# Last batch of a graph-network kernel: three score units by ScalarE and GpSimd, softmax by row maxima, last rows split five to three

**Trace summary.** The page is one execution under the profiler, slowest core; times in us unless marked ns, Lnnn a source line. Parts: engine busy times, 40 slices in busy tenths (PEclk is TensorE's granted clock), DMA queues, the critical chain, the costliest instruction groups (busy, mean ns, idle before and its releaser), DMA issues.

```text
span 678.1 us, 14796 instructions
## 1 busy us (share of the span) xinstructions
PE 660.4 (97%) x4820; PEld 626.1 (92%) x4820; DVE 441.3 (65%) x1354; ACT 343.2 (51%) x816; POOL 390.3 (58%) x443
## 2 busy tenths in 40 slices
PE   8999999999999999999999999999999999999991
PEld 8899989999899988999899998999989999899980
DVE  4736765767647677477665676666765767646476
ACT  5924583346734376263852638425583346713343
POOL 4895678417863288534875257832678417834303
PEclk9999999999999999999999999999999999999996
DMA  8528217253262613526153361625517244322332
GB/s 309 173 89 286 62 43 251 89 172 132 95 217 77 231 63 124 186 77 233 61 170 139 108 237 50 199 95 161 202 41 258 86 158 138 93 93 88 101 115 72
DMA packets 59434, 94.46 MB, mean 139 GB/s; under 512 B 5392, under 2 KB 21904, under 8 KB 59408
## 3 DMA queue, kind: packets, MB, share of 16 engines
q1 hardware_dynamic: 58992, 93.87, 41.7%
q10 hardware_dynamic: 416, 0.27, 0.1%
HBM read 85.72 MB, written 8.39 MB: 139 GB/s over the span
## 4 chain that ended last, share of the span: by engine, by line
PE 95%; ACT 2%; DVE 1%; DMA 1%; issue 1%; POOL 0%; SPq 0%; DVEq 0%; POOLq 0%
PE hop L1001 9%; PE hop L1003 9%; PE hop L1002 9%; PE hop L1080 9%; PE hop L1079 9%; PE hop L1081 8%; PE gen L1001 8%; PE gen L1003 8%; PE gen L1002 7%; PE misc L1001 2%; PE misc L1003 2%; PE misc L1002 2%; PE si_b L1193 2%; PE si_b L1194 2%; PE hop L1193 2%; PE hop L1194 2%
## 5 line engine op out<-in xcount | busy, mean ns | idle before, releaser
L398 POOL TENSOR_TENSOR a_lo<-m_unit,a_hi 128x512 fp32r<-128x512 f32 x128 | 164.0, 1297 | 32.0 <-ACT a_hi L546 20.8
L1001 PE MATMUL hop<-z_cat,a_hi 128*128 128x256 f32 x512 | 144.8, 283 | 0.0
L1003 PE MATMUL hop<-z_cat,a_lo 128*128 128x256 f32 x512 | 144.1, 281 | 0.0
L1002 PE MATMUL hop<-z_cat,a_hi 128*128 128x256 f32 x512 | 144.0, 281 | 0.0
L1080 PE MATMUL hop<-y_cat,a_hi 128*128 128x258 f32 x480 | 136.0, 283 | 0.0
L1079 PE MATMUL hop<-y_cat,a_hi 128*128 128x258 f32 x480 | 135.8, 283 | 0.0
L1081 PE MATMUL hop<-y_cat,a_lo 128*128 128x258 f32 x480 | 134.3, 280 | 0.0
L486 POOL TENSOR_TENSOR xn<-xw,xn 128x256 f32<-128x256 f32 x64 | 47.3, 739 | 95.0 <-ACT xw L650 95.0
L1001 PEld LDWEIGHTS hop<-z_cat,a_hi 128*128 128x128 f32 x512 | 96.4, 188 | 0.0
L1002 PEld LDWEIGHTS hop<-z_cat,a_hi 128*128 128x128 f32 x512 | 96.4, 188 | 0.0
L1003 PEld LDWEIGHTS hop<-z_cat,a_lo 128*128 128x128 f32 x512 | 96.4, 188 | 0.0
(11 more groups left out here) (185 smaller groups left out, 1480.2 us busy)
## 6 DMA issues: line engine op xcount, KB each, us to landing
m_unit<-adjT_dram SPq DMA_DIRECT2D x128, 256.0 KB, 4.9
stage<-adj_dram SPq DMA_DIRECT2D x128, 256.0 KB, 4.3
stage<-xT_dram SPq DMA_DIRECT2D x32, 256.0 KB, 3.8
xn<-x_dram SPq DMA_DIRECT2D x16, 512.0 KB, 4.6
out_dram<-v_sb SPq DMA_DIRECT2D x14, 512.0 KB, 3.3
out_dram<-v_sb SPq DMA_DIRECT2D x3, 256.0 KB, 2.1
xw<-Wk_dram SPq DMA_DIRECT2D x1, 512.0 KB, 6.3
xn<-bk_dram SPq DMA_DIRECT2D x1, 384.0 KB, 8.3
```

The source lines that it names most:

```text
L398: TT(a_lo[:, jt, cols], m_unit[:, u % MR, :], a_hi[:, jt, cols].bitcast(F32), ALU.subtract)\
L1001: mm(o, l_hi, r_hi, start=first, stop=False)
L1002: mm(o, l_hi, r_lo, start=False, stop=False)
L1003: return mm(o, l_lo, r_hi, start=False, stop=last)
```

**Starting point.**

| what | value |
|---|---|
| time, median of 3 (lowest to highest) | 678.93 us (678.67 to 679.37) |
| the profiled execution: own time, span | 679.86 us, 678.1 us |
| granted TensorE clock, mean | 0.991 |
| busy: PE, DVE, ACT, POOL | 97%, 65%, 51%, 58% |
| chain that ended last: PE, ACT, DVE, DMA | 95%, 2%, 1%, 1% |
| POOL, the four adds of the last rows (line 473) | 667.53 to 670.31 us |
| DMA rate in the full slices after 675 us | 381 to 385 GB/s |

**Computes.**

```python
# first layer: attention-weighted adjacency, two hops; then a residual and a layernorm
x = layernorm(x + L0(x, adj, ...))
# second layer
qk = einsum('bnd,ed->bne', x, W_qk)
q, k = split(qk, 2)                       # 64 columns each
v = einsum('bnd,ed->bne', x, W_v)
scores = einsum('bnd,bmd->bnm', q, k) / 8
w = sum(scores * adj, axis=-1)            # one number for each node
w = softmax(w, axis=nodes)
x = layernorm(x + w * v)
```

**Patch.** It acts on the last batch alone (its slots without a batch in front), but for the scale 1/8 of the scores, which now goes into every drain, and the maximum's sign.

- Units 4, 7 and 10 of the 16 are copied out of PSUM by ScalarE, multiplied by the adjacency on GpSimd, and summed by ScalarE. VectorE drains the other 13. The adjacency of units 8 to 15 is loaded into `m_unit`, not into the places of units 0 to 7.
- TensorE does v tiles 6 and 7 after all scores, not between them.
- The exponentials are taken against each partition's own maximum; a factor for each partition (`row_f`) brings them to the common maximum, in the total and in the weights.
- ScalarE and GpSimd form rows of tiles 0 to 4 (before: 0 to 3), VectorE those of 5 to 7. VectorE normalises tiles 5, 6, 7, then 0, 1, 2; ScalarE tiles 3 and 4. Stores: 5 to 7, 0 and 1, 2 (SyncE's queue), and 3 and 4 (ScalarE's).

```diff
+        ACT_ROWS = 5
+        ACT_TILES, DVE_TILES = slice(0, ACT_ROWS), slice(ACT_ROWS, NT)
+        DRAIN_ACT = (4, 7, 10)
+        DRAIN_DVE = tuple(u for u in range(SU) if u not in DRAIN_ACT)
...
+            def load_adj_last(g, v):
+
+                sp.wait_ge(a_lo_done, nth(g, UNITS, UNITS))
+                sp.dma_start(m_unit[:, v - SR, :],
+                             adj[g].rearrange("(n p) j -> p n j", p=P)[:, v - NT, HALF:2 * HALF])\
+                    .then_inc(s_adja[v - SR], 16)
...
                 if tail and not back:
-                    for n in range(TPH):
+                    for n in range(ACT_ROWS):
                         pool.wait_ge(pv_last, n + 1)
                         TT(xn[:, n, :], v_sb[:, n, :], xn[:, n, :], ALU.add).then_inc(y2_pool, 1)
-                    last_scale(t, 1, 1)
-                    last_scale(t, 0, 2)
+                    last_scale(t, DVE_TILES, 1)
+                    last_scale(t, ACT_TILES, 2)
+                    pool.wait_ge(last_mean, 1)
+                    TT(shift[:, 3:5], n_mean[:, 3:5], rstd[:, 3:5], ALU.mult).then_inc(shift2_done, 1)
...
+                if back and not front:
+                    for k, u in enumerate(DRAIN_ACT):
+                        pool.wait_ge(drain_copied, k + 1)
+                        wait_drain_adj(pool, g, u)
+                        TT(xw[:, k, :], xw[:, k, :], drain_adj(u), ALU.mult).then_inc(drain_times, 1)
...
+            def drain_copy(g, k):
+                u = DRAIN_ACT[k]
+                act.wait_ge(s_done, nth(g, SU, u + 1))
+                nc.scalar.mul(xw[:, k, :], score[u % 4][:, :], SCALE).then_inc(drain_copied, 1)
+
+            def drain_sum(k):
+                h, it = divmod(DRAIN_ACT[k], NT)
+                act.wait_ge(drain_times, k + 1)
+                nc.scalar.activation(xw[:, k, :], xw[:, k, :], ACT.Identity, accum_out=w_part[:, it, h:h + 1])\
+                    .then_inc(drain_summed, 1)
...
                     if tail and it == 1:
+                        act.wait_ge(wmax_done, nth(t, 1, 1))
+                        nc.scalar.activation(e_col[:, :], w_col[:, :], ACT.Exp, bias=n_row[:, :],
+                                             accum_out=e_sum[:, :]).then_inc(p_exp_done, 1)
                         act.wait_ge(nmax_done, nth(t, 1, 1))
-                        nc.scalar.activation(e_col[:, :], w_col[:, :], ACT.Exp, bias=n_max[:, :], scale=SCALE,
-                                             accum_out=e_sum[:, :]).then_inc(p_exp_done, 1)
+                        nc.scalar.activation(row_f[:, :], n_row[:, :], ACT.Exp, bias=n_max[:, :], scale=-1.0)\
+                            .then_inc(row_f_done, 1)
...
                     v_copy(g, front, tail, 3)
+                    v_copy(g, front, tail, 4)
+                    drain_copy(g, 0)
+                    drain_copy(g, 1)
+                    drain_sum(0)
+                    drain_copy(g, 2)
+                    drain_sum(1)
+                    drain_sum(2)
+                    return
...
+                last_moments(t, DVE_TILES, 1, NT - ACT_ROWS)
+                for n in range(ACT_ROWS):
                     dve.wait_ge(y2_pool, n + 1)
                     V.bn_stats(stats[:, n, :], xn[:, n, :]).then_inc(stats2_done, 1)
-                last_moments(t, 0, 2)
-                dve.wait_ge(shift2_done, nth(t, 2, 2))
-                for n in (2, 3):
-                    V.tensor_scalar(v_sb[:, n, :], xn[:, n, :], rstd[:, n:n + 1], shift[:, n:n + 1],
-                                    ALU.mult, ALU.add).then_inc(last_dve, 1)
+                last_moments(t, ACT_TILES, 2, NT)
+                V.tensor_scalar(n_mean[:, 3:5], mv[:, 3:5, 0], -1.0, None, ALU.mult).then_inc(last_mean, 1)
+                dve.wait_ge(rstd2_done, nth(t, 2, 1))
+                for n in range(ACT_ROWS, NT):
+                    last_normalise(n)
+                dve.wait_ge(rstd2_done, nth(t, 2, 2))
+                for n in range(3):
+                    last_normalise(n)
...
-                        V.tensor_reduce(g_max[:, :], p_max, AX_X, ALU.max).then_inc(gmax_done, 1)
-                        dve.wait_ge(gmax_done, nth(t, 1, 1))
-                        V.tensor_scalar(n_max[:, :], g_max[:, :], -SCALE, None, ALU.mult).then_inc(nmax_done, 1)
+                        V.tensor_reduce(n_max[:, :], p_max, AX_X, ALU.min).then_inc(nmax_done, 1)
...
-                    score_unit(g, front, 4)
-                    score_unit(g, front, 5)
+                    for u in range(TPH, SU):
+                        score_unit(g, front, u)
                     v_tile(g, front, 6)
-                    score_unit(g, front, 6)
-                    score_unit(g, front, 7)
                     v_tile(g, front, 7)
-                    for u in range(NT, SU):
-                        score_unit(g, front, u)
```

More of the change, by code:

```diff
@@ L83, in bass_gnn_pair @@
         ones = sb("ones", [P, P])
-        neg_half = sb("neg_half", [P, TPH])
+        neg_half = sb("neg_half", [P, NT])
         vec_cols = sb("vec_cols", [P, 3 * DC + 1])
@@ L100, in bass_gnn_pair @@
         w_col = sb("w_col", [P, NT])
-        w_max = sb("w_max", [P, 1])
-        g_max = sb("g_max", [P, 1])
+        n_row = sb("n_row", [P, 1])
         n_max = sb("n_max", [P, 1])
+        row_f = sb("row_f", [P, 1])
         e_col = sb("e_col", [P, NT])
@@ L165, in bass_gnn_pair @@
         last_dve = sem("last_dve")
+        last_mean = sem("last_mean")
         pv_last = sem("pv_last")
         y2_pool = sem("y2_pool")
+        drain_copied = sem("drain_copied")
+        drain_times = sem("drain_times")
+        drain_summed = sem("drain_summed")
         s_const = sem("s_const")
@@ L205, in bass_gnn_pair @@
         p_exp_done = sem("p_exp_done")
+        row_f_done = sem("row_f_done")
         out_done = sem("out_done")
@@ L224, in bass_gnn_pair @@
         wmax_done = sem("wmax_done")
-        gmax_done = sem("gmax_done")
         nmax_done = sem("nmax_done")
@@ L246, in nth, with drain_adj, wait_drain_adj @@
             return batch * per_batch + c
+        def drain_adj(u):
+            return stage[:, u, :] if u < SR else m_unit[:, u - SR, :]
+        def wait_drain_adj(eng, g, u):
+            if u < SR:
+                eng.wait_ge(s_adjs[u], nth(g, 16 * (SU // SR), 16))
+            else:
+                eng.wait_ge(s_adja[u - SR], nth(g + 1, 16, 16))
         def has_prior(batch):
@@ L338, in slot @@
                     rows = out[t].rearrange("(n p) d -> p n d", p=P)
[L339 to L343, removed]
+                    for n_done, tiles in ((3, DVE_TILES), (5, slice(0, 2)), (6, slice(2, 3))):
+                        sp.wait_ge(last_dve, n_done)
+                        sp.dma_start(rows[:, tiles, :], v_sb[:, tiles, :]).then_inc(s_last, 16)
                     return
@@ L374, in slot @@
                     for v in range(SR, SU):
-                        load_adj_s(g, front, v)
+                        if front:
+                            load_adj_s(g, front, v)
+                        else:
+                            load_adj_last(g, v)
             run_slots(sp, slot)
@@ L413, in norm_scale @@
                 pool.wait_ge(var, nth(b, 2, h + 1))
-                TT(rstd[:, half], var_e[:, half], neg_half[:, :], ALU.pow).then_inc(rs, 1)
+                TT(rstd[:, half], var_e[:, half], neg_half[:, 0:TPH], ALU.pow).then_inc(rs, 1)
                 pool.wait_ge(rs, nth(b, 2, h + 1))
@@ L424, in pair_scale, with last_scale @@
                 TT(shift[:, pair], n_mean[:, pair], rstd[:, pair], ALU.mult).then_inc(shift_done, 1)
-            def last_scale(t, h, k):
-                half = slice(TPH * h, TPH * h + TPH)
+            def last_scale(t, tiles, k):
                 pool.wait_ge(var2_done, nth(t, 2, k))
-                TT(rstd[:, half], var_e[:, half], neg_half[:, :], ALU.pow).then_inc(rstd2_done, 1)
+                TT(rstd[:, tiles], var_e[:, tiles], neg_half[:, tiles], ALU.pow).then_inc(rstd2_done, 1)
                 pool.wait_ge(rstd2_done, nth(t, 2, k))
-                TT(shift[:, half], n_mean[:, half], rstd[:, half], ALU.mult).then_inc(shift2_done, 1)
             def bias_sum():
@@ L556, in last_rows @@
                 act.wait_ge(p_done, nth(t, 1, 1))
-                for n in range(TPH):
+                for n in range(ACT_ROWS):
                     nc.scalar.mul(v_sb[:, n, :], v_sb[:, n, :], p_col[:, n:n + 1]).then_inc(pv_last, 1)
[L559 to L565, removed]
+                act.wait_ge(shift2_done, nth(t, 2, 1))
+                for n in (3, 4):
+                    nc.scalar.activation(v_sb[:, n, :], xn[:, n, :], ACT.Identity, bias=shift[:, n:n + 1],
+                                         scale=rstd[:, n:n + 1]).then_inc(out_done, 1)
+                act.wait_ge(out_done, nth(t, NT, 2))
+                act.dma_start(out[t].rearrange("(n p) d -> p n d", p=P)[:, 3:5, :], v_sb[:, 3:5, :])\
                     .then_inc(s_last, 16)
@@ L691, in slot @@
```

(76 more changed lines are left out.)

**Predicted.** The prediction took VectorE to bound the last batch's score units, with nothing overlapping after them. Drain 1.9, softmax 0.35 and last rows 0.05 sum to 2.3 us, giving 676.6 us, range 675.8 to 677.6.

**After the run.** About level: a run takes 0.22% less time than it did.

| what | before | after |
|---|---|---|
| time, median of 22 (lowest to highest) | 679.34 us (678.67 to 680.01) | 677.77 us (677.03 to 679.72) |
| ratio after / before | | 0.9978, 95% interval 0.9971 to 0.9984 |
| the profiled execution: own time, span | 679.86 us, 678.1 us | 677.45 us, 675.7 us |
| granted TensorE clock, mean | 0.991 | 0.992 |

Of the difference 0.79 us is there already in the first batch (VectorE's `n_mean` starts at 73.53 us before and at 72.74 after), and it is no larger where the last batch's q and k begin (644.23 and 643.44 us). So the end is read in stretches, each with a start of its own.

A forecast was written before the change was run, and what follows sets the result against it.

The forecast's parts named there:

- the last rows: Last batch's end, rows split five to three: ScalarE's store about 7.9 us after the weights, not 8.2; credit 0.05 us.
- the drain of the scores: Last batch's score units: three of twelve leave VectorE, v tiles 6 and 7 come last; end 1.9 us earlier.
- The fear for it: Drain: GpSimd's three multiplies hold VectorE off its memory, 3.9 us come back, kernel at 680.5 us; chance of slower 0.04.
- The softmax: Last batch, between maximum and total: negation (0.15 us plus hand-over) and accumulator read leave the path, about 0.35 us.

**Why the prediction missed, and what of it held.**

The forecast was 676.6 us, in a range of 675.8 to 677.6; the kernel took 677.77 us. The main cause of the gain is the one forecast, and the step that failed is the last rows, which were to gain 0.05 us and lost 0.41.

**The main cause of the gain, as forecast: the drain of the scores.** The prediction said that VectorE bounds the score units of the last batch, partly by its work and partly by waiting for scores that TensorE made behind v tiles, and that three units less and v tiles 6 and 7 last would end it 1.9 us earlier. Measured from ScalarE's copy of v tile 3 to the row sums: 1.83 us, 9.15 to 7.32 us. It takes both parts. With v tiles 6 and 7 last but all units on VectorE the stretch was 8.32 us, twelve units without a gap; with the three units moved but the v tiles between the scores it was 8.75 us, because VectorE then waited 2.58 us for scores. With both, VectorE still ends the drain, 1.35 us after TensorE's last score (661.57 and 660.22 us). The change also loads the adjacency of units 8 to 15 to a place of its own, ahead of the drain. Every kernel tried keeps that, so what it is worth stays open; in the kernel before, the last of these loads landed about 1.1 us before VectorE began its unit.

**The fear for it: not seen there.** I named as the way to a slower kernel that GpSimd's three multiplies could hold VectorE off its memory. GpSimd multiplied for 3.89 us in the drain, and VectorE's units stayed 0.61 us apart where scores were ready. VectorE's multiply takes one operand from PSUM and one from SBUF. By the Trainium skill, "SBUF — State Buffer", section "Who interferes with whom", a VectorE instruction with at most one SBUF input and outside the two-port modes does not contend with GpSimd; the trace agrees, with 0.61 us.

**The step that failed: the last rows.** The prediction gave the new split of the rows, five tiles for ScalarE and GpSimd and three for VectorE, 0.05 us of gain, with ScalarE's store issued 7.9 us after the first row instruction. It was issued after 8.54 us, and the rows, from that instruction to the end, became 0.41 us longer (11.15 to 11.56 us). With the old split put back and the rest of the change kept they took 11.10 us, so the loss is the split's. Within it, one instruction is the cause: VectorE's addition of epsilon to the variances of tiles 5 to 7, three numbers in a partition. The prediction has no term for a wait there. It took 0.75 us, because GpSimd was adding; it ended 0.02 us after GpSimd's fourth add. With that add held back the same instruction took 0.17 us. With ScalarE doing it, and GpSimd's adds as in the change, the store was issued after 8.03 us and the rows took 11.06 us, so having the instruction with its wait on VectorE cost 0.50 us. The old split wrote its first variances at 670.46 us, after GpSimd's four adds were over (670.31 us), and so never met them. So the hold that I had feared in the drain came in the rows. The same section of "SBUF — State Buffer" in the Trainium skill says that `tensor_scalar` can enter a two-port mode when its operands meet that mode's conditions, that the mode takes a pair of ports that GpSimd uses too, and that of two the one that issues second "**fully blocks**" until the first is done. The 0.75 against 0.17 us agrees with such a hold; which of the two issued first the records don't part, as they start 0.01 us apart, and no run here shows the mode.

The price could have been read beforehand, in the trace of the kernel before. There VectorE's `n_mean`, four numbers in a partition, took 0.56 to 0.58 us eight times of the 29 that line 805 issues it, and 0.17 us the others. Each of the eight began 0.19 us after the start of an add of GpSimd and ended 0.03 us behind it; this is the last of them.

```profile
636.07 0.73 POOL L486 TENSOR_TENSOR xn<-xw,xn 128x256 f32<-128x256 f32 x1 [2.18 <-ACT xw L650]
636.26 0.56 DVE L805 TENSOR_SCALAR n_mean<-mv 128x4 f32<-128x4 f32 x1
```

**The softmax: half of its term.** The prediction gave 0.35 us, in two parts: the negation of the maximum gone, and the read of the exponential's accumulator off the path. Measured 0.17 us (2.63 to 2.46). From the maximum to the next exponential it fell from 0.52 to 0.32 us, which is the first part. The second gave nothing: from that exponential's start to the total's matmul it is 0.44 us in both kernels (665.62 to 666.06, and 662.78 to 663.22), though after the change no accumulator is read behind it. What fills the 0.15 us between the factor's end and the matmul was not tried. The weights, now with two factors, took 0.29 us instead of 0.23.

**The sum.** 1.83 + 0.17 - 0.41 = 1.59 us against the 2.3 forecast. The time, 677.77 us, lies 0.17 us above the range's end for two reasons: the gain was 0.7 us smaller, and the forecast subtracted from the first three runs of before (678.93 us), while the median of 22 was 679.34. Either alone would have stayed inside: 678.93 - 1.57 is 677.36, and 679.34 - 2.3 is 677.04. A range of 1.8 us left too little for a base that moves by 0.4 us.

**What to carry to other kernels.**

Where one engine both waits for its input and has too much to do, price the two remedies together: here 0.83 and 0.40 us alone made 1.83 us together. And before a tiny VectorE instruction is put on a critical path, look at what GpSimd runs at that moment and next: adding epsilon to three variances in a partition took 0.75 us beside an add of GpSimd and 0.17 us with that add held back, and ScalarE did it in 0.30 us without holding VectorE.

**What the runs showed of the hardware that was not expected.**

- A VectorE `tensor_scalar` of 128x3 from SBUF to SBUF stood until GpSimd's fourth add of the last rows was over (0.75 us), but not until GpSimd was idle: the fifth add followed at once, and VectorE ended its instruction 0.02 us after the fourth. In the kernel before, an `n_mean` of 128x2 (line 846), started at 641.82 us and 0.64 us long, ends with GpSimd's add of 641.70 to 642.44 us.
- Not every instruction was held. `bn_stats`, one SBUF input, was not: in the kernel before four took 1.40 us beside GpSimd's adds (from 668.53 us) and 1.40 us after them (from 670.53). And three `tensor_scalar` of 128x256, with both scalars in SBUF, took 1.05 us beside GpSimd's power (from 669.82 us) and 1.06 us when it was over (from 671.29). Whether the instruction's form or GpSimd's power makes the difference was not tried.
- GpSimd's power takes time by the number: 0.86 us for three in a partition, 1.01 to 1.02 us for four, 1.26 us for five.
